# Ordering the expert blocks of a one-layer ViT with eight routed experts: full blocks of eight groups first, from a small table

### What is the reference?

```python
h = tokens(x)                                   # 32 x 37 x 256
h = h + layernorm(attention(layernorm(h))) * gamma + beta
t = layernorm(h).reshape(-1, 256)
prob = softmax(t @ switch_w + switch_b)
routes, p = argmax(prob), max(prob)             # one expert for each row
for e in range(8):
    y = gelu(t @ w1[e] + b1[e]) @ w2[e] + b2[e] # 256 -> 1024 -> 256
    out = where(routes == e, y, out)
h = h + out * p
```

### Which lines change?

The blocks that the first eight groups fill wholly come first, in the first five quads (20 blocks). Their small table is made on VectorE within the last groups' chain, in 10 and 8 steps, and the first quad's rows and b1 are fetched before the last two groups are scattered. All w1 strips of quad 0 come from DRAM instead of from copies. The full table, 25 steps, is made during quads 0 and 2; the blocks that are left (not full, or filled by the last three groups) follow from quad 5 on. Four small DMAs carry the later quads' experts to the row that the engines read. The 17 dummy products after the table go, and 8 and 3 stand within the last groups. Buffers of both phases are placed anew so that early loads hit no buffer in use.

```diff
+SEEN, EARLY = 8, 5
+assert (SEEN * T - (STRIP - 1) * EXPERTS) // STRIP >= EARLY * STRIPS
...
-        SOURCE_READY, TABLE_READY = 15, 19
-        START_PRODUCTS, WAIT_PRODUCTS, FETCH_PRODUCTS = 8, 6, 17
+        EARLY_EXPERTS, EARLY_ROWS = 10, 18
+        TABLE_READY = 25
+        START_PRODUCTS, WAIT_PRODUCTS, LAST_PRODUCTS = 8, 6, (8, 3)
...
# SyncE
-            sp.wait_ge(tables_steps, TABLE_READY)
-            sp.wait_ge(payload_copied, 2 * GROUPS)
-            for q in range(QUADS):
+            def spread_experts():
+                sp.wait_ge(tables_steps, TABLE_READY)
+                for strip in range(STRIPS):
+                    sp.dma_start(expert_in[0:1, strip * QUADS + EARLY:(strip + 1) * QUADS],
+                                 expert_of[strip * STRIP:strip * STRIP + 1, EARLY:QUADS]).then_inc(experts_known, 16)
+            sp.wait_ge(early_steps, EARLY_EXPERTS)
+            sp.wait_ge(projected, GROUPS)
+            first = [expert(sp, strip, 0) for strip in range(1, STRIPS)]
+            for half in range(2):
+                for strip in range(1, STRIPS):
+                    load_half(strip, first[strip - 1], half)
+            for q in range(1, QUADS):
+                if q == EARLY - 2:
+                    spread_experts()
+                if q == EARLY:
+                    sp.wait_ge(experts_known, 16 * STRIPS)
                 load_w1(q)
...
# GpSimd, within the last groups
                 fill_payload(G)
+                pool.wait_ge(early_steps, EARLY_ROWS)
+                landed(SEEN)
+                fetch(0)
+                pool.wait_ge(b1_written, 16)
+                pool.wait_ge(attn_g_made, GROUPS)
+                fetch_b1(0)
                 scatter_rows(G - 1)
                 scatter_rows(G)
...
# GpSimd, within the quads
-            pool.wait_ge(tables_steps, SOURCE_READY)
-            for i in range(PAYLOADS):
-                pool.wait_ge(rows_scattered[i], 16 * len(range(i, GROUPS, PAYLOADS)))
-            fetch(0)
-            pool.wait_ge(b1_written, 16)
-            pool.wait_ge(tables_steps, TABLE_READY)
-            fetch_b1(0)
             fetch(1)
             fetch_b1(1)
             fetch_b2(0)
             for q in range(QUADS):
                 if q >= 2:
                     store(q - 2)
+                if q + 2 == RING - 1:
+                    landed(GROUPS)
+                if q + 2 == EARLY:
+                    pool.wait_ge(tables_steps, TABLE_READY)
...
# ScalarE
-            act.wait_ge(tables_steps, TABLE_READY)
+            act.wait_ge(early_steps, EARLY_EXPERTS)
...
-            copy_w1(e, 0, 0)
-            copy_w1(e, 0, 1)
             copy_xT(0)
...
# TensorE, within the last groups
                 count(G - 2, 0)
+                keep_clock(LAST_PRODUCTS[0], ident, bank[5])
                 turn_normed2(G - 1, 0, other=1)
                 route(G - 1, 1)
                 turn_normed2(G, G - 1)
                 count(G - 1, 1)
                 route(G, 0)
+                keep_clock(LAST_PRODUCTS[1], ident, bank[5])
                 count(G, 0)
...
# TensorE, before the quads
-            pe.wait_ge(tables_steps, TABLE_READY)
-            keep_clock(FETCH_PRODUCTS)
+            pe.wait_ge(early_steps, EARLY_EXPERTS)
+            pe.wait_ge(own_rank, 4 * GROUPS)
...
# VectorE, within the last groups; both are chains of small steps, each waiting for the one before
                 normalize2(G - 2)
+                early_experts()
                 divide(G)
...
                 set_slots(G - 2)
+                early_rows()
                 inverse_deviations(GROUPS + 2)
                 add_residual(G)
...
# VectorE, within the quads
-            dve.wait_ge(tables_steps, TABLE_READY + 1)
+            dve.wait_ge(rows_scattered[2], 16 * len(range(2, GROUPS, PAYLOADS)))
             e1, e3 = expert(dve, 1, 0), expert(dve, 3, 0)
-            copy_w1(e1, 0, 0)
-            copy_w1(e1, 0, 1)
...
                 if q:
                     copy_w2(before1, before3, q, 0)
                     aim(q - 1)
+                if q == 0:
+                    all_experts()
+                if q == 2:
+                    all_rows()
```

More of the change, by code:

```diff
@@ L112, in vit_layer @@
         w2_strip = [None] + [experts_phase.take(KE * HIDDEN) for _ in range(STRIPS - 1)]
-        gathered_rows = [experts_phase.take(PAY) for _ in range(RING)]
-        b1_rows = [experts_phase.take(HIDDEN) for _ in range(2)]
+        b1_rows = [experts_phase.take(HIDDEN)]
         hidden_rows = experts_phase.take(HIDDEN)
         hT = experts_phase.take(HIDDEN)
-        xT = experts_phase.take(KE * P)
         result = [experts_phase.take(EMBED) for _ in range(2)]
         ffn_sum = experts_phase.take(EMBED)
+        last_gathered = experts_phase.take(PAY)
+        gathered_rows = [experts_phase.take(PAY) for _ in range(RING - 1)] + [last_gathered]
+        xT = experts_phase.take(KE * P)
+        b1_rows.append(experts_phase.take(HIDDEN))
         front = tokens_phase.take(KP * EMBED + KP * T)
@@ L132, in vit_layer @@
         q_bias = sb("q_bias", KE)
-        rows4_sb = tokens_phase.take(4 * EMBED)
-        bv, bo, gamma, beta = (rows4_sb[0:T, i * EMBED:(i + 1) * EMBED] for i in range(4))
         w_switch_sb = sb("w_switch_sb", KE * EXPERTS)
         b_switch_sb = sb("b_switch_sb", EXPERTS)
+        qT = tokens_phase.take(KE * T)
+        kT = tokens_phase.take(2 * KE * T)
+        normed = tokens_phase.take(EMBED)
+        inverse_wide = tokens_phase.take(EMBED)
+        inverseT = tokens_phase.take(KE * T)
+        big = tokens_phase.take(2 * HEADS * T)
+        probs, probsT = big[:, 0:HEADS * T], big[:, HEADS * T:2 * HEADS * T]
+        values = [tokens_phase.take(VALUES) for _ in range(2)]
+        weightedT = tokens_phase.take(KE * T)
         masks_sb = tokens_phase.take(MASK_COLS // 2).bitcast(bf16)
@@ L139, in vit_layer @@
         ones_b, ident_b = masks_sb[0:T, 5 * T:5 * T + P], masks_sb[0:T, 5 * T + P:6 * T + P]
+        normedT = tokens_phase.take(KE * T)
+        third_payload = tokens_phase.take(PAY)
+        tokens_phase.at = 6 * KE * HIDDEN
+        rows4_sb = tokens_phase.take(4 * EMBED)
+        bv, bo, gamma, beta = (rows4_sb[0:T, i * EMBED:(i + 1) * EMBED] for i in range(4))
         token_rows = tokens_phase.take(KE * HIDDEN)
@@ L145, in vit_layer @@
             (0, IN_FLIGHT), (IN_FLIGHT, IN_FLIGHT + 1), (IN_FLIGHT + 1, IN_FLIGHT + 2)))
[L146 to L152, removed]
+        normed2T = tokens_phase.take(KE * T)
+        payload = [tokens_phase.take(PAY) for _ in range(PAYLOADS - 1)] + [third_payload]
         sums = sb("sums", HEADS)
         inverse = sb("inverse", HEADS)
[L155 to L159, removed]
         stats = sb("stats", 18)
@@ L180, in vit_layer @@
         target = sb("target", 2, i32)
-        scratch = hidden_rows
+        scratch = b1_rows[1]
+        late_scratch = result[1]
         b1_turned = payload[1][0:EXPERTS * KH, 0:P]
@@ L185, in vit_layer @@
         needs_i = sb("needs_i", 2 * EXPERTS, i32)
+        late, starts = sums[:, 0:EXPERTS], sums[:, EXPERTS:2 * EXPERTS]
+        needs, last = inverse[:, 0:EXPERTS], inverse[:, EXPERTS:2 * EXPERTS]
+        part_of = top
+        early = of_experts[:, 0:EXPERTS]
+        ends, bases = of_experts[:, EXPERTS:3 * EXPERTS], of_experts[:, 3 * EXPERTS:5 * EXPERTS]
         of_quads = sb("of_quads", 4 * QUADS)
@@ L237, in vit_layer @@
         rows_scattered = [sem(f"rows_scattered_{i}") for i in range(PAYLOADS)]
-        tables_steps = sem("tables_steps")
+        early_steps, tables_steps, experts_known = sem("early_steps"), sem("tables_steps"), sem("experts_known")
         gathered = [sem(f"gathered_{r}") for r in range(RING)]
@@ L378, in _, with load_half @@
             load_patches(G)
+            def load_half(strip, e, half):
+                sp.dma_start(w1_half(w1_strip[strip], half),
+                             w1_half(experts[:, ds(e * KE * HIDDEN, KE * HIDDEN)], half)) \
+                    .then_inc(w1_loaded[half], 16)
             def load_w1(q):
@@ L383, in load_w1 @@
                 for half in range(2):
[L384 to L388, removed]
-            sp.wait_ge(tables_steps, TABLE_READY)
-            sp.wait_ge(payload_copied, 2 * GROUPS)
-            for q in range(QUADS):
+                    sp.wait_ge(ffn_hidden, halves(q - 1, half))
+                    load_half(3, e, half)
+            def spread_experts():
[14 more added lines that the diff above has]
+                    sp.wait_ge(experts_known, 16 * STRIPS)
                 load_w1(q)
@@ L465, in step, with landed @@
                     scatter_rows(t - 5)
[L467 to L481, removed]
+            def landed(groups):
+                for i in range(PAYLOADS):
+                    pool.wait_ge(rows_scattered[i], 16 * len(range(i, groups, PAYLOADS)))
             def fetch(q):
@@ L508, in fetch_b2, with finish @@
                     .then_inc(b2_loaded[q % RING], 16)
+            def finish():
```

(157 more changed lines are left out.)

### What did one profiled run look like?

The page is one execution under the profiler, slowest core; times in us unless marked ns, Lnnn a source line. Parts: engine busy times, 40 slices in busy tenths (PEclk is TensorE's granted clock), DMA queues, the critical chain, the costliest instruction groups (busy, mean ns, idle before and its releaser), DMA issues.

```text
span 298.2 us, 7521 instructions
## 1 busy us (share of the span) xinstructions
PE 255.6 (86%) x2505; PEld 174.7 (59%) x2505; DVE 178.7 (60%) x509; ACT 175.4 (59%) x597; POOL 96.2 (32%) x122
## 2 busy tenths in 40 slices
PE   8479899999999999996957219589999999999992
PEld 6368686887878878776745118125444555444551
DVE  1234276577877878767265585035686666776762
ACT  1016886977979779787682122345476555675640
POOL 0120210305225043153213530733344464644212
PEclk9779999999999999997885555689999999999999
DMA  6881955754515392100101015778666887667500
GB/s 209 258 307 73 393 185 227 291 200 179 199 40 191 99 393 86 34 9 25 33 2 29 12 39 184 214 231 274 218 191 231 250 262 238 203 228 221 169 20 35
DMA packets 19247, 49.82 MB, mean 167 GB/s; under 512 B 5128, under 2 KB 5672, under 8 KB 17162
## 3 DMA queue, kind: packets, MB, share of 16 engines
q1 hardware_dynamic: 12170, 35.27, 33.9%
q0 software_dynamic: 7040, 14.08, 15.9%
HBM read 45.34 MB, written 3.99 MB: 165 GB/s over the span
## 4 chain that ended last, share of the span: by engine, by line
PE 43%; ACT 30%; DMA 9%; issue 7%; DVE 5%; SPq 2%; POOL 1%; another core or an unknown queue 1%; ACTq 0%; POOLq 0%; DVEq 0%
ACT arena L581 18%; PE bank L945 14%; PE bank L964 12%; ACT arena L558 5%; ACT arena L568 4%; DMA arena<-in_masks_dram 4%; PE bank L776 4%; PE bank L772 4%; PE bank L976 3%; DMA rows_dram<-arena,slot 3%; DVE top L1064 3%; PE bank L751 2%; ACT arena L554 2%; DMA arena<-rows_dram,source_rows 1%
## 5 line engine op out<-in xcount | busy, mean ns | idle before, releaser
L581 ACT ACTIVATE arena<-bank,top 111x111 f32<-111x111 f32 x176 | 59.5, 390 | 18.7 <-DVE top L1064 18.7
L945 PE MATMUL bank<-expert_weights,arena 128*32 x88 | 42.3, 624 | 3.2 <-ACT arena L672 1.3
L964 PE MATMUL bank<-arena 128*32 128x256 f32 x528 | 44.8, 381 | 0.1
L964 PE MATMUL bank<-expert_weights,arena 128*32 x176 | 42.8, 381 | 0.5
L581 ACT ACTIVATION_READ_ACCUMULATOR arena<-bank,top 111x1 f32 x176 | 42.8, 243 | 0.0
L945 PE MATMUL bank<-arena 128*32 128x512 f32 x264 | 42.5, 624 | 0.0
L413 POOL TENSOR_SCALAR var_eps<-moments 111x3 f32<-111x3 f32 x15 | 3.5, 236 | 113.7 <-DVE moments L1019 113.6
L664 ACT ACTIVATE arena<-expert_weights 128x1024 f32 x22 | 23.3, 1062 | 24.3 <-remote 19.6
L657 ACT ACTIVATE arena<-expert_weights 128x1024 f32 x22 | 23.2, 1059 | 20.6 <-PE bank L945 13.8
L964 PEld LDWEIGHTS bank<-expert_weights,arena 128*32 128x32 f32 x176 | 18.2, 109 | 18.8 <-issue 10.5
L1064 DVE TENSOR_REDUCE top<-bank 111x4 f32<-111x444 f32 x44 | 24.2, 613 | 8.1 <-PE bank L776 8.1
(11 more groups left out here) (124 smaller groups left out, 517.3 us busy)
## 6 DMA issues: line engine op xcount, KB each, us to landing
expert_weights<-in_experts_dram SPq DMA_DIRECT2D x16, 1024.0 KB
arena<-in_experts_dram SPq DMA_DIRECT2D x22, 512.0 KB
arena<-in_patches_dram SPq DMA_DIRECT2D x10, 333.0 KB, 3.0
arena<-in_w_embed_dram SPq DMA_DIRECT2D x3, 256.0 KB, 4.0
arena<-in_w_qk_dram SPq DMA_DIRECT2D x1, 512.0 KB
arena<-in_rows_dram SPq DMA_DIRECT2D x1, 512.0 KB, 5.2
arena<-in_masks_dram SPq DMA_DIRECT2D x1, 344.3 KB
expert_weights<-in_patches_dram SPq DMA_DIRECT2D x1, 333.0 KB, 7.4
```

Source lines behind the costliest of these rows:

```text
L581: ins = nc.scalar.activation(probs[0:T, n * T:(n + 1) * T], scores[r][0:T, j * T:(j + 1) * T], ACT.Exp, bias=top[0:T, n:n + 1], accum_out= ...
L945: ins = mm(p_hidden[half][rows_of(strip), :], xT[:, k * P + strip * STRIP:k * P + (strip + 1) * STRIP], w1, start=(k == 0), stop=(k == KE ...
L964: ins = mm(p_ffn[q % 2][rows_of(strip), 0:EMBED], hT[:, f * P + strip * STRIP:f * P + (strip + 1) * STRIP], w2, start=(f == 0), stop=(f == ...
```

### How fast was the old version?

| | before |
|---|---|
| median of 3 runs | 299.64 us (296.32 to 300.48) |
| the profiled execution | 300.28 us, span 298.2 us |
| TensorE busy | 255.6 us (86%) |
| VectorE busy | 178.7 us (60%) |
| ScalarE busy | 175.4 us (59%) |
| GpSimd busy | 96.2 us (32%) |
| granted TensorE clock, 165 to 175 us / 175 to 190 us / 218 to 289 us | 0.50 / 0.61 / 1.00 |

### Faster or slower?

Change in run time: +1.5%.

| | before | after |
|---|---|---|
| median | 298.36 us (10 runs, 296.32 to 302.08) | 304.41 us (10 runs, 299.97 to 311.95) |
| the profiled execution | 300.28 us, span 298.2 us | 304.87 us, span 302.3 us |
| TensorE busy | 255.6 us | 251.7 us |
| VectorE busy | 178.7 us | 183.1 us |
| DMA, whole execution | 49.82 MB | 51.92 MB |

The change made the kernel slower: the ratio after to before is 1.0152, with a 95% interval of 1.009 to 1.0214. It is a loss of 1.5%, clear of the noise; the interval reaches just past 2%, so whether the loss is over 2% isn't settled.

A forecast was written before the change was run, and what follows sets the result against it. The prediction took the chain to be bound, where the change acts, by a relay through DRAM from last scatter to first gather. It summed 299.6 - 12.2 + 2.1 = 289.5 us, range 284 to 296.

The forecast's parts named there:

- the charge for the full table: Quads 0 and 2: 25 VectorE steps, some 5 us, with quad 3's weights waiting; part hides, 2.1 us charged.
- The saving ahead of the experts: Last scatter to first expert product: first gather needn't wait for the last scatter; product at 178.5 us, 12.2 us saved.
- The sharing of the DMA engines with 3 MB of early w1 loads: First gather, from some 171 us: 4 us alone, but sharing with weights needing 12.6 us at 249 GB/s, till about 177.
- The small table in the last groups: Last group's residual: eight steps of about 0.2 us delay it about 0.5 us beyond the 1.21 us wait.
- The rival named in advance: Loads hold gather and last scatters 10 us, table 4 more, eating the saving: about 302 us; no separate chance given.
- The dummy products: In TensorE's waits: should neither cost nor bring much; no size given.

### Why was the prediction wrong?

It gave 289.5 us and a gain; the kernel took 304.41 us, 1.0152 of before (1.009 to 1.0214). The step that failed is the charge for the full table, third below.

**The saving ahead of the experts: right in kind, somewhat too large.** A saving of 12.2 us to the first product was forecast, because the first gather no longer waits for the last scatter. From the last group's slots (the end of VectorE's work on the tokens) to the first product it went from 16.05 to 5.38 us, 10.7 us less. The sharing of the DMA engines with 3 MB of early w1 loads was seen, but priced too low: the gather was given from 171 to 177 us, some 6 us, and took 8.38 us where it took 3.59 before. That it landed at 176.08 us, close to the 177 expected, was luck, since the slots of this execution came 2.6 us sooner than in the one before.

**The small table in the last groups: right in kind.** The prediction charged 0.5 us beyond the idle time there. From the slots' rank step of the eighth group to the last group's slots the time went from 18.92 to 19.90 us, 1.0 us more, and to 20.2 us in each of the other five executions profiled. No run parts the table's share from that of the dummy products in the same place.

**The charge for the full table, 2.1 us: here the prediction failed.** It saw that quad 3's weights wait for the table, and supposed that part of the wait hides and the rest costs 2.1 us. This is the main cause of the loss: the hold costs 13.3 us from quad 3's row transposes to quad 4's (22.92 us against 9.62), with 11.8 us in which TensorE waited for the w1 load, and after them a first layer at a lowered clock (5.78 us against 3.64). The term was mis-sized because it was priced by the table's length, 5 us, and not by the moment when it ends. VectorE comes to the second half only after all its work for quad 2, at 209.0 us, and ends it at 212.0. The four small DMAs and the register reads then added 4.3 us on SyncE before the load, and the load 3.7 us to land, while TensorE stood. Yet SyncE is free for that load at about 202 us: with the four small DMAs that carry the table's experts, and their wait for it, moved behind the loads of quads 3 and 4, it went out at 201.84 us and the kernel took 296.1 us against 304.37 for the change on the same chip. With the order kept and the second half of the table made one quad sooner the kernel took 293.3 us, and the wait was gone. Both moves of the same pair, table and load, take the loss away; that is what shows the cause.

**What the prediction left out.** Quad 1's w1 load landed 7.39 us after its issue and TensorE stood 3.7 us for it, and the stage that followed ran at a granted clock of 0.76; that is 4.7 us in all, from quad 1's row transposes to quad 2's (12.94 us against 8.27). The prediction put nothing down for it. Before, the same load met GpSimd's queue as it ran empty: that queue's gathers were over about 1 us after the load was issued, and nothing waited. With the first gather no longer waiting for the last scatter, GpSimd's scatters and the gathers of quads 0 to 2 follow each other closely and reach past the load. With the four small DMAs moved back alone the load landed in 7.06 us, and with 0.49 MB taken out of GpSimd's queue besides, by a shorter b1 gather, in 4.74 us; what that is worth in the kernel's time, no run shows beyond its noise. The Trainium skill says in "DMA: Bandwidth & Descriptors", section "Queues, rings and completion order", that a DMA engine takes its queues in turn, packet by packet. In the trace with the small DMAs moved back this fits the stretch from 185 to 187.5 us, where both queues moved data (0.24 and 0.61 MB). In the 2.5 us before it GpSimd's moved 0.55 MB and SyncE's 0.02. Some 1.0 us of that is the load's own start, since quad 3's load in the same trace, issued at 201.84 us, moved its first bytes 1.0 us later though GpSimd's queue moved 0.02 MB in that time; why quad 1's took 2.2 us to start stays open.

**The rival named in advance** had a slower end at 302 us, by loads that hold gather and scatters for 10 us and a table that costs 4 more. Its time was near; its weights were not: the gather lost 4.8 us and the table side 13.3. With 2 of the 3 MB of loads replaced by copies again, and the four small DMAs moved back, the kernel took 296.49 us, no better than the 296.1 with the small DMAs moved back alone.

**The dummy products** were forecast to bring and cost little. No run changed them alone, so that stays open; the granted clock was 0.50 in the 5 us ahead of the first product.

### What carries over to other kernels?

When a late result is moved off the critical path, price it by when it is ready in its new place and by everything that stands behind it in the queues that wait for it, not by how long it takes to make. A queue that issues in order, like SyncE's here, turns one wait for a table into a wait of every load behind it: put the loads that don't need the table ahead of it, or make the table sooner. And a start that comes earlier meets transfers that used to be over by then; look for what the other queues move at the new time.

### What did the runs show of the hardware beyond that?

Four DMAs of a few numbers each, from SBUF to SBUF, held SyncE's queue for 2.97 us, 0.65 to 0.85 us each, where the issue of a 512 KB load of w1 took 0.37 us.

Each of the two long waits of TensorE cost more than its length. After the 11.8 us without work the products of the first layer ran slowly for another 4.3 us. The stretches on either side of 224.5 us in the kernel after (the columns are as above, the granted clock the third value from the end):

```profile
220.24:224.50 4.26, 4.26 (x20) 1.02 (x24) 0.50 (x1) 0.45 (x1) 0.00 (x0) 0.50 0.25 96
224.50:231.00 6.50, 6.50 (x94) 3.59 (x90) 3.77 (x8) 3.60 (x5) 2.12 (x2) 0.99 0.66 215
```

and single products in its timeline, PE alone:

```profile
220.24 1.05 PE L983 MATMUL bank<-expert_weights,arena 128*32 x1 [11.80 <-DMA arena<-in_experts_dram]
...
223.65 1.06 PE L983 MATMUL bank<-expert_weights,arena 128*32 x1
...
224.50 0.64 PE L983 MATMUL bank<-expert_weights,arena 128*32 x1
...
224.99 0.59 PE L983 MATMUL bank<-expert_weights,arena 128*32 x1
```

The granted clock was 0.50 there, the level of 1.2 GHz, and then 0.99, that of 2.4 GHz. After the wait of 3.7 us ahead of quad 1 the products took 1.05 us as well.
